# Second layer of a graph network: when the softmax of a half pass is begun, and over which groups its steps are spread

### What is the reference?

```python
logit = ld[dst] + ls[src] + be                  # ld, ls: one number for each node
logit = where(logit >= 0, logit, 0.01 * logit)
m = segment_max(logit, dst)
ev = exp(logit - m[dst])
denom = segment_sum(ev, dst)
c = segment_sum(hv[src] * (ev / denom[dst])[:, None], dst)   # hv = x @ w_proj + b_proj
h = concatenate([elu(c), x]); h = relu(relu(h @ w1 + b1) @ w2 + b2)
```

### What does the change do?

The logits of half pass q+3, not of q+2, are made in the middle of the sums of half pass q; the steps of the softmax are put at other groups; the logits `lg` get a second buffer and the weights `evr` a third. The start of the layer is arranged accordingly. Of the last two half passes the places are not changed.

```diff
-        fw, bk, mM, low, lg = (z([T]) for _ in range(5))
+        fw, bk, mM, low = (z([T]) for _ in range(4))
+        lg = [z([T]) for _ in range(2)]
-        evr = sb("evr", [128, 2, 2, SC])
+        evr = sb("evr", [128, 3, 2, SC])
 ...
 # SyncE: the two loads of a half pass are issued in turn, the second for the half pass before
+            in_turn(HALVES, [(0, load_near), (1, load_marks)])
 ...
 # ScalarE, after a longer start
-            for q in range(-1, HALVES - 1):
+            for q in range(HALVES - 1):
                 if q == LATE - 1 or q == LATE:
                     low_part(q + 1)
                 exps(q + 1)
-                spread_at(q + 4)
-                if q + 2 < LATE:
-                    low_part(q + 2)
+                spread_at(q + 5)
                 keep_ev(q + 1)
+                if q + 5 < HALVES:
+                    edges(q + 5, 0)
+                if q + 3 < LATE:
+                    low_part(q + 3)
                 if q + 4 < HALVES:
-                    edges(q + 4, 0)
-                if q + 3 < HALVES:
-                    keep_z(q + 3, (q + 3) % 2)
-                if q + 4 < HALVES:
-                    edges(q + 4, 1)
+                    keep_z(q + 4, q % 2)
+                if q + 5 < HALVES:
+                    edges(q + 5, 1)
 ...
 # TensorE
             last_max(1)
+            dst_logits(3, range(SC))
+            run_max(1)
+            logits(2)
             for q in range(HALVES):
                 for g in range(QG):
-                    if q + 2 < LATE and g == 4:
-                        logits(q + 2)
+                    if q + 3 < LATE and g == 4:
+                        logits(q + 3)
                     if q == LATE - 1 and g == 0:
                         logits(LATE)
                     sums(q * QG + g)
-                    dst_logits(q + 3, portions[g])
-                    if q + 1 < LATE:
-                        if g == 1:
-                            run_max(q + 1)
-                        if g == 4:
-                            spread_ev(q + 1)
-                        if g == 6 and q + 2 < LATE:
-                            last_max(q + 2)
+                    dst_logits(q + 4, portions[g])
+                    if g == 1 and q + 2 < LATE:
+                        last_max(q + 2)
+                    if g == 2 and q + 1 < LATE:
+                        spread_ev(q + 1)
+                    if g == 5 and q + 2 < LATE:
+                        run_max(q + 2)
 ...
 # VectorE
+            scans(2)
             for n in range(HALVES * QG):
 ...
-                if q + 2 < LATE and g in (1, 3, 5):
-                    steps[g // 2](q + 2)
+                if g == 0 and q + 2 < LATE:
+                    running_max(q + 2)
+                if g == 3 and q + 3 < LATE:
+                    scans(q + 3)
+                if g == 4 and q + 2 < LATE:
+                    exponents(q + 2)
                 if q == LATE - 1 and g < 3:
                     steps[g](LATE)
```

More of the change, by code:

```diff
@@ L388, in _, with load_near, load_marks @@
             sp.dma_start(ldB[0:BLOCKS, :], ld_d[0, :].rearrange("(b p) -> b p", p=128)).then_inc(ldB_in, 16)
-            def load_group(q, s):
+            def load_near(q):
                 after(sp, sq2_a, 2 * (q - 1))
-                sp.dma_start(near[:, s, :], meta[4:5, ds(q * (SC * T), SC * T)].broadcast_to([128, SC * T])).then_inc(near_in[s], 16)
+                sp.dma_start(near[:, q % 2, :], meta[4:5, ds(q * (SC * T), SC * T)].broadcast_to([128, SC * T])).then_inc(near_in[q % 2], 16)
+            def load_marks(q):
                 after(sp, dif_ok, q - 1)
-                sp.dma_start(mts[s][0:SC], meta[1:4, ds(q * (SC * T), SC * T)].rearrange("k (t e) -> t k e", e=T)).then_inc(meta_in[s], 16)
-            for q in range(2 * PASSES):
-                load_group(q, q % 2)
+                sp.dma_start(mts[q % 2][0:SC], meta[1:4, ds(q * (SC * T), SC * T)].rearrange("k (t e) -> t k e", e=T)).then_inc(meta_in[q % 2], 16)
+            in_turn(HALVES, [(0, load_near), (1, load_marks)])
             sp.wait_ge(t_mm, (HALVES - 2) * QG)
@@ L647, in keep_ev @@
                 act.wait_ge(ev_tr, q + 1)
-                nc.scalar.copy(evr[:, q % 2], bank[7][:, 0:2 * SC].rearrange("p (a t) -> p a t", a=2)).then_inc(ev_ok, 1)
+                nc.scalar.copy(evr[:, q % 3], bank[7][:, 0:2 * SC].rearrange("p (a t) -> p a t", a=2)).then_inc(ev_ok, 1)
             def edges(q, c):
@@ L670, in _ @@
             edges(2, 1)
-            for q in range(-1, HALVES - 1):
+            low_part(1)
+            exps(0)
+            keep_ev(0)
+            spread_at(3)
+            edges(3, 0)
+            keep_z(2, 0)
+            edges(3, 1)
+            low_part(2)
+            spread_at(4)
+            edges(4, 0)
+            keep_z(3, 1)
+            edges(4, 1)
+            for q in range(HALVES - 1):
                 if q == LATE - 1 or q == LATE:
@@ L856, in dst_logit @@
                     pe.wait_ge(lw_ok, q + 1)
+                    after(pe, lg_ok, q - 1)
                 if j % HC == 0:
@@ L872, in last_max @@
                 pe.wait_ge(sc_ok, 3 * q + 1)
-                after(pe, run_ok, 2 * q)
+                after(pe, cr, 3 * q)
                 nc.tensor.matmul(bank[6][0:1, 0:SC], fw[0:SC, T - 1:T], ident[0:SC, 0:SC], start=True, stop=True).then_inc(last_tr, 1)
@@ L1133, in scans @@
                 dve.wait_ge(low_ok, q + 1)
-                after(dve, dif_ok, q)
-                v.tensor_tensor(lg[0:SC, :], bank[4 + s][0:SC, T:2 * T], low[0:SC, :], ALU.max).then_inc(lg_ok, 1)
+                after(dve, dif_ok, q - 1)
+                v.tensor_tensor(lg[s][0:SC, :], bank[4 + s][0:SC, T:2 * T], low[0:SC, :], ALU.max).then_inc(lg_ok, 1)
                 dve.wait_ge(lg_ok, q + 1)
@@ L1138, in scans @@
                 after(dve, last_tr, q)
-                v.tensor_tensor_scan(out=fw[0:SC, :], data0=starts, data1=lg[0:SC, :], initial=NEG, op0=ALU.add, op1=ALU.max).then_inc(sc_ok, 1)
-                v.tensor_tensor_scan(out=bk[0:SC, ::-1], data0=finishes[:, ::-1], data1=lg[0:SC, ::-1], initial=NEG, op0=ALU.add, op1=ALU.max).then_inc(sc_ok, 1)
+                v.tensor_tensor_scan(out=fw[0:SC, :], data0=starts, data1=lg[s][0:SC, :], initial=NEG, op0=ALU.add, op1=ALU.max).then_inc(sc_ok, 1)
+                v.tensor_tensor_scan(out=bk[0:SC, ::-1], data0=finishes[:, ::-1], data1=lg[s][0:SC, ::-1], initial=NEG, op0=ALU.add, op1=ALU.max).then_inc(sc_ok, 1)
             def running_max(q):
@@ L1163, in exponents @@
                 dve.wait_ge(cr, 3 * q + 3)
-                v.tensor_tensor(dif[0:SC, 0:T], lg[0:SC, :], mM[0:SC, :], ALU.subtract).then_inc(dif_ok, 1)
+                v.tensor_tensor(dif[0:SC, 0:T], lg[q % 2][0:SC, :], mM[0:SC, :], ALU.subtract).then_inc(dif_ok, 1)
             def hot_blocks(c):
@@ L1193, in weigh @@
                     dve.wait_ge(ev_ok, q + 1)
-                made = v.tensor_scalar(EW[n % (AHEAD + 1)][:, j, :], iota_w, relT[:, t:t + 1], evr[:, q % 2, 0, t % SC:t % SC + 1], ALU.is_equal, ALU.mult)
+                made = v.tensor_scalar(EW[n % (AHEAD + 1)][:, j, :], iota_w, relT[:, t:t + 1], evr[:, q % 3, 0, t % SC:t % SC + 1], ALU.is_equal, ALU.mult)
                 if t + 1 == tiles_in(n).stop:
@@ L1203, in sum_up @@
                 after(dve, sum_ok, t)
-                v.scalar_tensor_tensor(out=win, in0=win, scalar=evr[:, n // QG % 2, 1, t % SC:t % SC + 1], in1=bank[n % 4][:, j * 128:(j + 1) * 128],
+                v.scalar_tensor_tensor(out=win, in0=win, scalar=evr[:, n // QG % 3, 1, t % SC:t % SC + 1], in1=bank[n % 4][:, j * 128:(j + 1) * 128],
                                        op0=ALU.mult, op1=ALU.add).then_inc(sum_ok, 1)
```

### Where does the old version spend its time?

One profiled execution on the slowest core, in us unless ns is written; L12 is line 12 of the kernel. 1 busy time (PEld: TensorE's weight loads), 2 busy tenths in 40 slices (PEclk: granted clock), 3 DMA queues, 4 the chain that ended last, 5 costly groups with the idle time before them and its releaser, 6 DMA issues.

```text
span 4354.6 us, 60188 instructions
## 1 busy us (share of the span) xinstructions
PE 2639.4 (61%) x16540; PEld 2160.6 (50%) x16540; DVE 2392.1 (55%) x7836; ACT 1600.1 (37%) x2320; POOL 3103.1 (71%) x3270
## 2 busy tenths in 40 slices
PE   3878778778778778788544344344344443444456
PEld 3766666666666666666323343343343343343342
DVE  3655656556656556556745455455455455454466
ACT  1645545545545445455432222222222222222214
POOL 4777777777777777777477777777777777777740
PEclk7999999999999989889856666666666666666667
DMA  6755555555555554554133223222223223222220
GB/s 149 213 169 156 156 166 153 159 163 152 164 161 150 168 159 147 171 158 145 43 93 87 79 79 87 79 79 87 79 79 87 79 78 87 79 78 87 79 63 30
DMA packets 413816, 508.85 MB, mean 117 GB/s; under 512 B 101418, under 2 KB 334308, under 8 KB 413486
## 3 DMA queue, kind: packets, MB, share of 16 engines
q1 hardware_dynamic: 299310, 285.24, 20.9%
q0 software_dynamic: 105056, 217.07, 18.6%
q10 hardware_dynamic: 9122, 2.75, 0.3%
HBM read 489.02 MB, written 15.68 MB: 116 GB/s over the span
## 4 chain that ended last, share of the span: by engine, by line
POOL 55%; issue 20%; PE 14%; DMA 5%; DVE 5%; DVEq 1%; ACTq 0%; ACT 0%; SPq 0%; POOLq 0%
POOL G L469 43%; POOL X L469 13%; PE bank L893 5%; DVE Z L1204 2%; DMA G<-q_tab,srcT 1%; PE bank L780 1%; PE bank L859 1%; DMA X<-x_tab,srcT 1%; DMA G<-x_tab,srcT 1%; DVE Z L1194 1%; PE bank L787 1%; PE bank L804 1%; PE bank L779 1%; DMA X<-in_x 1%; PE bank L869 1%
## 5 line engine op out<-in xcount | busy, mean ns | idle before, releaser
L469 POOL DMA_INDIRECT G<-q_tab,srcT x1612 | 1525.2, 946 | 541.1 <-issue 488.1
L469 POOL DMA_INDIRECT G<-x_tab,srcT x832 | 789.6, 949 | 258.3 <-issue 246.5
L469 POOL DMA_INDIRECT X<-x_tab,srcT x780 | 738.6, 947 | 237.7 <-issue 232.8
L1062 DVE TENSOR_TENSOR accT<-accT,bank 128x128 f32 x1612 | 454.5, 282 | 782.5 <-PE bank L804 746.3
L779 PE MATMUL bank<-ident,G 128*128 128x128 f32 x1612 | 484.4, 301 | 445.1 <-DMA G<-q_tab,srcT 400.9
L1204 DVE SCALAR_TENSOR_TENSOR Z<-Z,evr,bank 128x128 f32 x1612 | 546.8, 339 | 227.3 <-issue 163.8
L780 PE MATMUL bank<-Z 128*128 128x128 f32 x3224 | 626.7, 297 | 0.0
L1194 DVE TENSOR_SCALAR Z<-iota,relT,evr 128x128 f32<-128x128 f32 x1612 | 560.9, 360 | 10.1 <-ACT evr L648 9.7
L780 PEld LDWEIGHTS bank<-Z 128*128 128x128 f32 x3224 | 555.6, 215 | 0.6 <-issue 0.6
L1044 DVE TENSOR_TENSOR_SCAN Z<-Z,bank 128x512 f32<-128x512 bf16 x403 | 513.3, 1274 | 47.0 <-PE bank L787 47.0
L779 PEld LDWEIGHTS bank<-ident,G 128*128 128x128 f32 x1612 | 248.3, 154 | 479.6 <-DMA G<-q_tab,srcT 434.8
(11 more groups left out here) (192 smaller groups left out, 3336.0 us busy)
## 6 DMA issues: line engine op xcount, KB each, us to landing
Z<-p_tab SPq DMA_DIRECT2D x1612, 64.0 KB
Z<-meta SPq DMA_DIRECT2D x62, 896.0 KB, 6.1
Z<-meta SPq DMA_DIRECT2D x62, 832.0 KB, 4.5
Z<-meta SPq DMA_DIRECT2D x62, 768.0 KB
G<-q_tab,srcT POOLq DMA_INDIRECT x1612
G<-x_tab,srcT POOLq DMA_INDIRECT x832
X<-x_tab,srcT POOLq DMA_INDIRECT x780
x_tab<-X SPq DMA_DIRECT2D x13, 264.0 KB, 2.1
```

Of the source, the lines that this page charges most:

```text
L469: return pool.indirect_dma_start(to, None, of, bass.IndirectOffsetOnAxis(ap=srcT[:, t:t + 1], axis=0))
L1062: v.tensor_tensor(win, win, bank[6 + k % 2][:, j * 128:(j + 1) * 128], ALU.add).then_inc(acc_ok, 1)
```

### What were the times without the change?

| | before |
|---|---|
| median of three runs | 4355.32 us (4352.9 to 4357.28) |
| profiled execution, its own time | 4356.29 us |
| its span | 4354.6 us |
| POOL (GpSimd) busy | 3103.1 us, 71% |
| PE (TensorE matmul) busy | 2639.4 us, 61% |
| DVE (VectorE) busy | 2392.1 us, 55% |
| ACT (ScalarE) busy | 1600.1 us, 37% |
| chain of waits, by engine | POOL 55%, issue 20%, PE 14%, DMA 5%, DVE 5% |

### Faster or slower?

New time over old: 1.0045, so close to no change.

| | before | after |
|---|---|---|
| median of eight runs each | 4355.91 us (4352.9 to 4357.28) | 4375.02 us (4371.54 to 4377.74) |
| ratio to before, 95% interval | | 1.0045 [1.0034, 1.0056] |
| span of the profiled execution | 4354.6 us | 4372.2 us |

The kernel became slower by 19.1 us, 0.45%. The page of the kernel after, part 1 (busy time, share of the span, instructions): TensorE's busy time fell by 129 us against the table of before, and bought nothing.

What follows compares the result with a forecast made beforehand. GpSimd's gathers were taken to set the pace, with nothing gained in the steady part. In the tail, 38.4 us for 62 tiles plus 32.23 us for 52 put the end 3.4 us later: 4358.5 us, likely 4352 to 4368.

Steps and rivals of the forecast that it cites:

- a tail that grows by 3.4 us: End of the second layer: VectorE ends half pass 60 at 4204.8 us, 3.4 us later, moving the kernel's end equally.
- GpSimd's gathers set the pace: Second layer, steady part: about 32.5 us of gathering per half pass of 26 tiles, whatever the softmax does; nothing gained.
- The sums fall back by one half pass: Middle of the sums of half pass q: TensorE waits for rows of q+3, not q+2, delaying sums one half pass.
- the ring: Buffer of four half passes of gathered rows: overwritten tiles are summed some 15 us before, so no GpSimd wait.
- At most about 2 us can be won at the tail: Tail: VectorE began the last softmax only 1.85 us after the last rows, which bounds any gain.
- The 52 tiles of half passes 59 and 60: Tail on VectorE: 32.23 us, 0.62 us a tile with softmax steps; the last softmax and its sums stay as before.
- The 62 tiles ahead of them: VectorE before half pass 59: last 10 tiles of 56, all of 57 and 58, 38.4 us, to 4172.5 instead of 4169.12.
- VectorE begins these tiles at 4134.09: Tail: VectorE's start on the 62 tiles was put at 4134.09 us, the time taken from the kernel before.
- The way to a slower kernel: Tail: 62 tiles stall like 38 tiles in 35.0 us, taking 57 us; about 4377 us; slower by over 0.2%: chance 0.17.

### Why was the prediction wrong?

The forecast was 4358.5 us, with a tail that grows by 3.4 us; measured were 4375.02 us, 19.1 us more than before. The main cause of the measured outcome: TensorE waits for the gathered rows one half pass earlier in its order of work, so that the sums fall back against the gathers, and VectorE has to make that up behind the last rows. From the arrival of the rows of half pass 59 to the end of half pass 60 it takes 83.67 us, before 68.23, with 114 tiles to sum up instead of 96. That wait, put alone into the kernel before, gave 4378.57 us against 4356.64; with the softmax of half pass 59 alone put back to its old place the changed kernel took 4361.04 us instead of 4375.02.

- *GpSimd's gathers set the pace, and the steady part gains nothing.* Right. A half pass lasts 32.65 us, before 32.66, and GpSimd waited for TensorE 2.7 us in 1,200, in pieces no longer than its issue gap.
- *The sums fall back by one half pass, and the ring has room for it.* Right. The rows arrive at the same pace whatever is to be done with them; asking for them earlier in the order of work means that more of the work stands behind the wait.
- *At most about 2 us can be won at the tail.* Right as a bound; nothing was won.
- *The 52 tiles of half passes 59 and 60 take 32.23 us, and the last softmax and its sums are as before.* Right: 32.21 us after (4187.80 to 4220.01), and from there to the end 152.19 us, before 153.25.
- *The 62 tiles ahead of them take 38.4 us, 0.62 us a tile, so that the end moves by 3.4 us.* This is the step that failed. The number of tiles is right, the price is not: they took 50.49 us (4137.31 to 4187.80), 0.81 us a tile, 12.1 us more. Of these, about 9.9 us (11.4 less 1.5) are the pauses of VectorE at the start of a half pass, where it loads the window starts of 26 tiles (the places that their sums are added to): 5.06, 1.30 and 5.04 us in this stretch, 11.4 us. The stretch from which I took 0.62 us held a single one, of 1.28 us, or 1.5 us scaled to 62 tiles. The pause of half pass 59, 4.96 us in the kernel before, ended at 4169.12, just where I began to measure; the 3.4 us are 38.4 less the 35.0 us that the kernel before took up to there, and the 35.0 held 6.3 us of pauses, the 38.4 only 1.5. The other 2.2 us of the 12.1 were not traced; these tiles also bring more of the writing of weights (64 beside 62 sums; 36 beside 52 in the stretch from which I took 0.62 us). In the steady part such pauses cost nothing, because VectorE waits for rows there anyway (203 us in 600, before and after); in a tail with no such waits each one counts.
- *VectorE begins these tiles at 4134.09, as before.* It began them at 4137.31, 3.2 us later, because the rows of 59 came later, a term that the sum put at nothing. In the profiled runs the gathers of the layer took 2018.3 us before (first to last start) and 2023.8 us after, without a wait to show for it: one gather kept GpSimd busy for 952 ns on average (2700 to 3900 us), before 948. With half pass 59 put back they took 2020.6 us, with the smaller loads 2021.4 us, and with the lag alone 2018.6 us. Whether the new order slows the gathers by these few us was not tested; it may be part of the 5 of the 19.1 us that putting back half pass 59 did not win.
- *The way to a slower kernel: the added half pass at the pace of the stretch from 4134.09 to 4169.12, 38 tiles in 35.0 us, so 57 us for 62, about 4377 us.* The mechanism came true, the size is in part luck. That stretch held 44 tiles, not 38: 0.80 us each, which makes 49.4 us for 62 tiles, near the 50.49 measured, and a time of about 4370 us. The miscount put about 8 us on top, and so the 4377 us lie by luck within 2 us of the measured time. What that stretch shared with the added tiles was the pauses of the loads, more than waits for rows.

On the load, the Trainium skill, page "Runtime: NRT & Kernel Launch", section "Instruction fetch mechanics", gives about 200 ns for each register that a tensor load fills, bulk loads included; for 26 registers that is an estimate of 5.2 us. The page speaks of loads from HBM, here they come from on-chip memory; the loads of odd half passes, 5.82 us, come near it, those of even ones, 2.07 us, do not.

### What carries over to other kernels?

Where data arrives at a fixed pace, moving a stage that needs it earlier in the order of work doesn't bring the data sooner: it moves the wait ahead of other work, and that work then lies behind the last arrival. Before such a change, look how long after the last arrival each engine is still busy, and add the work that the new order puts there. Price that work from a stretch that holds every recurring pause, also those that waits hide in the steady part; and if a deeper lead is wanted in the steady part, let it run out before the end, as putting back the last half pass did for 14 of the 19 us.

### What did the runs show that was not expected?

The load of 26 window starts takes VectorE 5.82 to 5.85 us when the number of the half pass is odd and 2.07 to 2.09 us when it is even, in all 62 half passes of the kernel before and of the changed one (the pause that is left of it is about 5.05 or 1.30 us). With the starts loaded four at a time, each load of four took 0.96 to 0.98 us in an odd half pass and 0.34 to 0.36 us in an even one. A half pass takes 104 bytes of that list, so the odd ones begin 8 bytes off a multiple of 16 bytes, counted from the start of the list, and so do all their loads of four; whether that is the reason was not tried. Loads of four, in the tail, left 7.6 us of pauses in 15 pieces in place of 10.4 us in 3.
